# One sorted region per expert in a mixture-of-experts layer: 71 tiles in three lists, with finished tiles scattered back

### Which function is being tuned?

```python
# x: (16, 256, 128)
x = x + attention(layernorm(x))            # 16 heads of 8, rotary embedding, softmax
xf = layernorm(x).reshape(-1, 128)         # T = 4096 tokens
gates = sigmoid(xf @ Wg)                   # (T, 8)
vals, idx = top_k(gates, 2)
vals = vals / vals.sum(axis=-1, keepdims=True)
w = zeros((T, 8)).at[arange(T)[:, None], idx].add(vals)
shared = silu(xf @ Ws1) * (xf @ Ws3) @ Ws2
h = silu(einsum('td,edf->tef', xf, We1)) * einsum('td,edf->tef', xf, We3)
routed = einsum('tef,efd,te->td', h, We2, w)
x = x + ((shared + routed) / 3).reshape(x.shape)
```

### What was edited?

The groups become 8, 5 and 3 batches, and an expert now has one region in DRAM for all of them. Each group's rows are placed behind the rows of the groups before it, by running counts (`NEXT`). A list of tiles is drawn up after each group, of which the first two hold only tiles that are full already: 25, 20 and 26 tiles, together 71. Each scattered row carries, in a 129th word, its row number in the output. SyncE loads the tiles one by one into a ring of 16, at rows read from a list. GpSimd scatters each finished tile straight to its rows in token order with one indirect DMA, by that word. Afterwards SyncE fetches these rows with plain loads; all combines stand behind the tiles. The routing steps of the first group are spread over iterations 10 to 13 of the attention loop, and the DRAM buffers are no longer filled with zeros, apart from one block and the rows behind each region's end.

```diff
-GB = (6, 6, 4)
+GB = (8, 5, 3)
...
-GTX = max(GT)
-SLOTS = tuple(2 * t + NE - 1 for t in GT)
+FULL = tuple(2 * sum(GT[:g + 1]) - (NE - 1) for g in range(NG - 1)) + (2 * NT + NE - 1,)
+SLOTS = tuple(FULL[g] - (FULL[g - 1] if g else 0) for g in range(NG))
...
-TILE_GROUP = [g for g in range(NG) for _ in range(SLOTS[g])]
-TRI = 3
-TRIPLES = [(g, j, min(TRI, SLOTS[g] - j)) for g in range(NG) for j in range(0, SLOTS[g], TRI)]
-TILE_AT = [(k, m) for k, (_, _, n) in enumerate(TRIPLES) for m in range(n)]
+W = D + 1
+NOWHERE = 1 << 20
+T = NT * P
+REGION = T + P
+ZROWS = SLOTS[NG - 1] * P
+XROWS = ZROWS + NE * REGION
+RING = 16
 SH1 = 3
...
+            n, big = GT[g], GT[g] * NE
+            flat = XF[:, NB * S * 3 // 4:NB * S] if g == 0 else temps[:, 0:ROUTE_WORDS]
+            tiles_ = [flat[:, k * big:(k + 1) * big].rearrange("p (t e) -> p t e", t=n) for k in range(4)]
...
+            def load(i):
+
+                if i in SLOT0:
+                    g = SLOT0.index(i)
+                    sp.wait_ge(list_ok, g + 1)
+                    for k in range(2):
+                        sp.wait_ge(sc_st[g][k], 16 * GT[g])
+                    if g == NG - 1:
+                        sp.wait_ge(zero_st, 16 * len(ZERO_PARTS))
+                        sp.wait_ge(tail_st, 16 * NE)
+                if i >= RING:
+                    sp.wait_ge(ys_st[i % RING], 16 * (i // RING))
+                row = sp.value_load(TOFF[0:1, i:i + 1], min_val=0, max_val=XROWS - P)
+                sp.dma_start(XS[:, i % RING, :], xs[bass.ds(row, P), :]).then_inc(xs_ld[i % RING], 16)
+
+            def clear_tails():
+
+                sp.wait_ge(tail_ok, 1)
+                for e in range(NE):
+                    row = sp.value_load(TAIL[0:1, e:e + 1], min_val=0, max_val=XROWS - P)
+                    sp.dma_start(xs[bass.ds(row, P), :], ZT[:, :]).then_inc(tail_st, 16)
...
+            sp.wait_ge(sb_ok, NB * H)
+            for i in range(NTILES):
+                if i == SLOT0[NG - 1] - 12:
+                    clear_tails()
+                load(i)
...
+            def fetch(c):
+
+                if c == 0:
+                    sp.wait_ge(pv_ok, NB * G)
+                    for n in range(RING):
+                        sp.wait_ge(ys_st[n], 16 * len(range(n, NTILES, RING)))
+                if c * CT >= NY:
+                    sp.wait_ge(cb_ok, 2 * (c - NY // CT) + 2)
+                at = c * CT % NY
+                sp.dma_start(Y[:, at:at + CT, :, :], ys_v[:, c * CT:(c + 1) * CT, :, :]).then_inc(y_ld[c], 16)
...
+                sp.wait_ge(cb_ok, 2 * c + 2)
                 sp.dma_start(out_v[:, c * CT:(c + 1) * CT, :], X[:, c * CT:(c + 1) * CT, :]).then_inc(out_ok, 16)
 
+            for c in range(NY // CT):
+                fetch(c)
             for c in range(NCH):
                 store(c)
+                if c + NY // CT < NCH:
+                    fetch(c + NY // CT)
...
+            def scatter(g, k, lo, hi):
+
+                if lo == 0 and k == 0:
+                    pool.wait_ge(slot_ok, g + 1)
+                    pool.wait_ge(xn2_ok, sum(GB[:g + 1]))
+                    pool.wait_ge(zero_st, 16 * len(ZERO_PARTS))
+                for t in range(GT0[g] + lo, GT0[g] + hi):
+                    pool.indirect_dma_start(
+                        out=xs[:, :], in_=XN2[:, t, :], in_offset=None,
+                        out_offset=bass.IndirectOffsetOnAxis(ap=SLOT[:, t, k:k + 1].bitcast(mybir.dt.uint32), axis=0),
+                    ).then_inc(sc_st[g][k], 16)
...
+            def second_ids(g):
+
+                pool.wait_ge(sc_st[g][0], 16 * GT[g])
+                lo, hi = GT0[g], GT0[g] + GT[g]
+                pool.tensor_scalar(XN2_ID[:, lo:hi, D], cst[:, C_ID + lo:C_ID + hi], 1.0, None, ALU.add).then_inc(id_ok, 1)
+                pool.wait_ge(id_ok, g + 1)
+
+            def rows_back(i):
+
+                pool.wait_ge(tde_ok, i + 1)
+                pool.wait_ge(xs_ld[i % RING], 16 * (i // RING + 1))
+                row = XS_ID[:, i % RING, D:D + 1]
+                n = i - SLOT0[NG - 1]
+                if n >= 0:
+                    pool.wait_ge(back_ok, n + 1)
+                    row = BACK[:, n:n + 1].bitcast(mybir.dt.uint32)
...
+                    out=ys[:, :], in_=YS[:, i % RING, :], in_offset=None,
+                    out_offset=bass.IndirectOffsetOnAxis(ap=row, axis=0),
+                ).then_inc(ys_st[i % RING], 16)
...
-                        scatter(0, n)
+                if i == NB - 2:
+                    scatter(0, 0, 0, 13)
+                if i == NB - 1:
+                    scatter(0, 0, 13, GT[0])
+                    second_ids(0)
+                    scatter(0, 1, 0, 5)
+                if i == NB:
+                    scatter(0, 1, 5, 10)
...
-            for n in range(12, 2 * GT[0]):
-                scatter(0, n)
-            for g in range(1, NG):
-                scatter_ready(g)
-                for n in range(2 * GT[g]):
-                    scatter(g, n)
-
-            pool.wait_ge(pv_ok, NB * G)
-            for g in range(NG):
-                upto = sum(1 for a, _, _ in TRIPLES if a <= g)
-                for n in range(2):
-                    pool.wait_ge(ys_st[n], 16 * len(range(n, upto, 2)))
-                for n in range(2 * GT[g]):
-                    gather(g, n)
+            scatter(0, 1, 10, GT[0])
+            scatter(1, 0, 0, GT[1])
+            second_ids(1)
+            scatter(1, 1, 0, GT[1])
+            for i in range(NTILES):
+                rows_back(i)
+                if i % 2 and i // 2 < 2 * GT[2]:
+                    n = i // 2
+                    if n == GT[2]:
+                        second_ids(2)
+                    scatter(2, n // GT[2], n % GT[2], n % GT[2] + 1)
...
+                step(dve.tensor_tensor(filled, whole.rearrange("p (e o) -> p e o", o=1).broadcast_to([1, NE, NT]),
+                                       full.broadcast_to([1, NE, NT]), op=ALU.is_gt))
+                step(dve.tensor_reduce(whole, filled, op=ALU.add, axis=AX.X))
+                step(dve.tensor_tensor(fresh[:, lead:], whole, USED[:, :], op=ALU.subtract))
...
+                for k, (a, b) in enumerate(((fresh, ends), (ends, fresh), (fresh, ends))):
+                    step(dve.tensor_tensor(b[:, lead:], a[:, lead:], a[:, lead - (1 << k):lead + NE - (1 << k)], op=ALU.add))
+                step(dve.tensor_tensor(offset, USED[:, :], starts, op=ALU.subtract))
+                step(dve.scalar_tensor_tensor(offset, offset, float(P), base[0:1, :], op0=ALU.mult, op1=ALU.add))
...
+                step(dve.tensor_tensor(past, number, ends[:, lead:].rearrange("p (o e) -> p o e", o=1)
+                                       .broadcast_to([1, n, NE]), op=ALU.is_ge))
+                step(dve.tensor_tensor(hot, number, starts.rearrange("p (o e) -> p o e", o=1)
+                                       .broadcast_to([1, n, NE]), op=ALU.is_ge))
+                step(dve.tensor_reduce(line[:, 0:n], past, op=ALU.add, axis=AX.X))
+                step(dve.tensor_scalar(EID[:, rows], line[:, 0:n], float(NE - 1), None, ALU.min))
...
+                step(dve.tensor_tensor(hot, hot, past, op=ALU.subtract))
+                step(dve.tensor_reduce(whole, hot.rearrange("p j e -> p e j"), op=ALU.add, axis=AX.X))
+                step(dve.tensor_tensor(USED[:, :], USED[:, :], whole, op=ALU.add))
+                step(dve.tensor_tensor(hot, hot, offset.rearrange("p (o e) -> p o e", o=1).broadcast_to([1, n, NE]),
+                                       op=ALU.mult))
+                step(dve.tensor_reduce(line[:, 0:n], hot, op=ALU.add, axis=AX.X))
+                dve.tensor_tensor(TOFF[:, rows], line[:, 0:n], cst[0:1, C_FULL:C_FULL + n], op=ALU.add).then_inc(list_ok, 1)
...
                 reduce(1)
                 if gates:
                     norm_mean(stat2, mv2, mvs2)
-                routing = ROUTE_AT[i] if i in ROUTE_AT else None
-                if routing == 0:
+                if i == ROUTE_AT:
+                    route_gates(0)
+                if i == ROUTE_AT + 1:
+                    route_first_best(0, 0)
+                if i == ROUTE_AT + 2:
+                    route_first_best(0, 1)
+                    route_both(0)
+                if i == ROUTE_AT + 3:
+                    route_sums(0, range(2, TURNS[0]))
+                if i == NB - 1:
                     dve.wait_ge(lo_ok, NB)
                     dve.wait_ge(hi_ok, NB)
-                if routing is not None:
-                    route_top(routing)
-                if routing == 0:
-                    route_weights(routing)
+                    route_top(1)
                 if i == NB:
-                    dve.wait_ge(pv_ok, (NB - 2) * G)
-                    route_starts(1)
-                    route_slots(1)
-                    route_owners(1)
+                    tiles_ready(0)
+                    tiles_from(0)
                 reduce(2); reduce(3)
                 if front and not front_first:
```

(221 more changed lines are left out.)

176 lines of the change are left out of this document (42 added, 134 removed).

### What does the profiler show before the change?

How to read it: one execution, slowest core, us unless ns; L and a number is a source line. 1 busy time by engine, 2 the same in 40 slices (tenths; PEclk the granted TensorE clock), 3 DMA queues, 4 the chain that set the end, 5 groups by cost and what they waited for, 6 DMA issues and landing times. The chain is left out here.

```text
span 515.5 us, 11910 instructions
## 1 busy us (share of the span) xinstructions
PE 476.6 (92%) x3711; PEld 376.1 (73%) x3711; DVE 374.8 (73%) x919; ACT 300.4 (58%) x738; POOL 346.2 (67%) x567
## 2 busy tenths in 40 slices
PE   4589999999999999999999699598999999999994
PEld 3346777777777777777777466357999999999663
DVE  5388688888888788887888888246766568767446
ACT  2115668767776886787687468333555555555310
POOL 4695887688678767777885406777777277067771
PEclk9659999999999999999999899789999999999998
DMA  5442154323223322634232001113444455344532
GB/s 156 100 105 53 41 173 139 91 64 96 58 70 75 94 60 59 208 95 125 65 71 52 18 2 40 40 53 97 132 143 134 123 139 141 91 133 124 153 94 76
DMA packets 55917, 48.73 MB, mean 95 GB/s; under 512 B 7345, under 2 KB 50481, under 8 KB 55857
## 3 DMA queue, kind: packets, MB, share of 16 engines
q1 hardware_dynamic: 51760, 39.58, 28.4%
q0 software_dynamic: 4096, 8.40, 5.6%
HBM read 16.36 MB, written 17.43 MB: 66 GB/s over the span
## 5 line engine op out<-in xcount | busy, mean ns | idle before, releaser
L795 DVE TENSOR_REDUCE MX<-ps 128x2 f32<-128x512 f32 x256 | 169.4, 686 | 48.1 <-PE ps L1075 45.8
L513 ACT ACTIVATE PR<-ps 128x512 f32<-128x512 f32 x256 | 147.6, 601 | 65.1 <-PE ps L1093 63.5
L1075 PE MATMUL ps<-KZ,QK 96*128 96x512 f32 x256 | 119.3, 472 | 12.5 <-DVE MX L795 7.9
L1093 PE MATMUL ps<-QK,KZ 128*128 128x256 f32 x512 | 114.2, 307 | 0.5 <-ACT PR L513 0.4
L1093 PEld LDWEIGHTS ps<-QK,KZ 128*128 128x128 f32 x512 | 91.1, 191 | 29.9 <-issue 18.1
L389 POOL DMA_INDIRECT PR<-ys,SLOT x64 | 63.3, 990 | 42.8 <-DMA ys<-late 23.3
L1337 PE MATMUL ps<-tok,VX 128*128 128x128 f32 x680 | 90.0, 275 | 2.1 <-DVE VX L988 2.0
L420 POOL TENSOR_SCALAR KZ<-QK,cst 128x256 fp32r<-128x256 f32 x192 | 89.4, 488 | 0.0
L1337 PEld LDWEIGHTS ps<-tok,VX 128*128 128x128 f32 x680 | 82.6, 192 | 2.8 <-DVE VX L988 2.8
L373 POOL DMA_INDIRECT xs<-XN,SLOT x64 | 63.1, 986 | 19.5 <-issue 19.5
L1044 PE MATMUL ps<-PR,VX 128*32 128x256 f32 x1024 | 74.2, 385 | 1.3 <-ACT PR L513 0.9
(11 more groups left out here) (118 smaller groups left out, 636.6 us busy)
## 6 DMA issues: line engine op xcount, KB each, us to landing
QK<-HL SPq DMA_DIRECT2D x192, 64.0 KB, 2.0
HL<-xs SPq DMA_DIRECT2D x27, 192.0 KB
ys<-late SPq DMA_DIRECT2D x27, 192.0 KB
xs<-XF SPq DMA_DIRECT2D x8, 512.0 KB, 3.5
up_raw<-in_w_up SPq DMA_DIRECT2D x9, 256.0 KB, 2.9
out<-X SPq DMA_DIRECT2D x8, 256.0 KB, 2.9
QK<-QK SPq DMA_DIRECT2D x16, 96.0 KB, 2.2
xs<-XF SPq DMA_DIRECT2D x3, 448.0 KB, 3.9
```

The lines of the kernel that those rows point to most:

```text
L513: act.activation(PR[:, h % 8, :, :], ps[:, SB + (pb + h) % 3, :].rearrange("p (a t) -> p a t", a=TT), ACT.Exp, scale=SCALE).then_inc(ex_ok, 1)
L795: dve.tensor_reduce(MX[:, qt, 2 * hp:2 * hp + 2], ps[:, SA + u % 2, :].rearrange("p (h k) -> p h k", h=2), op=ALU.max, axis=AX.X).then_inc ...
L1075: mm(ps[:, SA + u % 2, :], QK[0:KA, pa, 0, g, qt * P:(qt + 1) * P], KZ[0:KA, pa, g, j:j + 2, :], start=True, stop=True).then_inc(sa_ok, 1)
L1093: last = mm(ps[:, SB + (pb + h) % 3, kt * S:(kt + 1) * S], KZ[:, pb, g, j, kt * P:(kt + 1) * P], QK[:, pb, 0, g, :], start=True, stop=True)
```

### How fast was the old version?

| what | value |
| --- | --- |
| time, median of 3 runs | 518.07 us (517.69 to 519.23) |
| the profiled execution, its own time | 517.29 us |
| its span in the profile | 515.5 us |
| TensorE matmuls, busy | 476.6 us (92%) |
| VectorE, busy | 374.8 us (73%) |
| ScalarE, busy | 300.4 us (58%) |
| GpSimd, busy | 346.2 us (67%) |
| TensorE matmuls busy, 365 to 485 us (tiles) | 118.58 of 120 us, granted clock 1.00 |
| TensorE matmuls busy, 325 to 335 us (end of attention) | 5.14 of 10 us, granted clock 0.73 |
| TensorE matmuls busy, 500 to 515 us | 8.32 of 15 us, granted clock 0.85 |
| indirect DMA on GpSimd, scatters (64) and gathers (64) | 0.99 us each on the engine |

### What did the forecast say?

TensorE was taken to bound the tiles, VectorE the added list steps and three tail chunks. The sum was 518.1 - 20.6 - 1 + 8 + 7 - 1 = 510.5 us, with a range of 503 to 518 us.

### Faster or slower?

New time over old: 1.0132, so slower.

The changed kernel takes 525.61 us (median of 4 runs, 524.3 to 527.07), the kernel before 518.65 us beside it (4 runs, 517.69 to 520.16). The ratio is 1.0132, with a 95% interval of 1.0093 to 1.0171: slower by 1.3%. The profiled executions have spans of 515.5 and 524.2 us, a difference of 8.7 us.

| stretch | before | after | difference |
| --- | --- | --- | --- |
| start to the first tile | 356.1 us | 362.5 us | +6.4 us |
| tiles (85, then 71) | 125.7 us | 121.5 us | -4.2 us |
| tail | 33.7 us | 40.2 us | +6.5 us |

The account below looks back on a forecast made before the run.

Parts of the forecast that it names:

- fourteen tiles fewer: Expert tiles behind the attention loop: TensorE bounds them at 1.47 us each, so 20.6 us go, plus about 1 us of waits.
- the way to the first tile: VectorE after the last attention batch: added list steps cost 8 us, spread routing gives back about 1 us.
- the tail: Behind the tiles: three chunks at VectorE's pace lose 1.5 us each, one more combine costs 2.3 us; together about 7 us.
- The step that failed: Tile returns on GpSimd: one indirect DMA of 0.99 us per tile, below TensorE's 1.47 us, so GpSimd should keep up.
- The strongest way to be slower: GpSimd's returns need 1.8 us a tile, the ring fills, tiles take 23 us longer, ending near 527 us; slower: chance 0.12.
- Some 26 small list steps: VectorE, between the last batch's row statistics and their means: at 0.25 us each they add 6.5 us.
- steps ahead of the last residual: List steps on the path to the first tile, ahead of the last residual: perhaps 1.5 us more.
- spreading the first group's routing over four iterations: In the attention loop: routing spread over four attention batches should give back about 1 us.
- one more combine at the end: At the very end of the tail: one more combine adds 2.3 us.

### Why was the prediction wrong?

The prediction was 510.5 us, faster by 1.5%; the kernel became slower by 1.3%, 525.61 us against 518.65 us. It added up three terms: 21.6 us less for fourteen tiles fewer, and about 7 us more each for the way to the first tile and for the tail, the stretch behind the last tile.

**The main cause: the returns of finished tiles on GpSimd starve the ring of loads.** The tiles are loaded into a ring of 16 buffers, and a buffer is loaded again only when GpSimd has sent the rows of the tile that was in it back to DRAM. The change leaves 71 tiles of 85, and at 1.47 us a tile about 21 us should have gone. The tiles gave back 4.2 us. With the returns of the first 45 tiles sent as plain stores from ScalarE's queue to consecutive rows, the tiles took 106.0 us instead of 121.5 us, and the kernel 510.64 us. So the term was right in what fewer tiles are worth (125.7 - 106.0 = 19.7 us), and 15.5 us of it were lost with the returns on GpSimd. Of these, 11.1 us are waits of TensorE for loads (11.5 us against 0.4 us), and some 2.3 us the lower clock behind the longest wait.

**The step that failed** is the sentence that GpSimd sends back one tile per indirect DMA, 0.99 us each, "below the 1.47 us of a tile, so it should keep up even with the last twelve scatters between". Three things were missing in it:

- 0.99 us is the mean busy time of one instruction, not the distance to the next. In the changed kernel's trace 0.30 us of issue follow each, and with the 0.97 us that most of them take they come every 1.27 us. The trace of the kernel before has nearly the same distance (scatters start at 333.41 and 334.67 us), so this could have been read.
- Between the returns stand the last twelve scatters, one to two tiles. That is three DMAs, 3.82 us, for two tiles, 1.91 us a tile against TensorE's 1.47 us, up to the last scatter at 420.78 us.
- The returns start late. Ten scatters of the second group, behind a wait of 1.65 us for the first choice's rows to land, are in GpSimd's order before the first return, which starts at 375.44 us; the first tile's rows were written from 366.1 us on.

Counted as a whole, GpSimd had from 362.1 us on ten scatters, 71 returns and twelve scatters to issue: 93 x 1.27 = 118 us by the measured distance, more than the 106.0 us that the tiles need by themselves. The sum is no bound on the tiles, as the returns may end up to 16 tiles behind them (115.4 us were measured with only SyncE's clears moved), but it leaves GpSimd no slack. How much each of the three costs, no run separates. Late landings come on top: with the clears moved, three of the returns that TensorE's waits go back to landed 3.1 to 4.3 us after their issue, against 2.4 us at the median.

The strongest way to be slower, as the prediction put it (1.8 us a tile, the ring fills, near 527 us), was this mechanism; it was given a chance of 0.12. That its number lies so near the measured 525.61 us is in part chance: it let all 71 tiles run at 1.8 us, while the returns came at 1.91 us a tile only up to 420.78 us, and the clears told next were not in it.

**What the prediction did not see at all** is the order on SyncE. The eight stores that clear the region ends stand between the loads 32 and 33 (counted from 0) and take 8.6 us there; the longest wait of TensorE, 8.5 us, ended on the load behind them. With them moved behind load 15, where SyncE waits for the first return anyway, the kernel took 517.77 us and the tiles 115.4 us, 6.1 us less. This is not a second loss beside the first: with the returns off GpSimd and the clears left in place, the transposes waited 0.4 us in all. The clears bite because the ring is already empty when they come: TensorE had waited for loads four times before the clears began at 410.93 us.

**The way to the first tile was right.** Some 26 small list steps between the statistics and the means of the last batch's norm were put at 6.5 us, steps ahead of the last residual at 1.5 us, with 1 us back from spreading the first group's routing over four iterations: 7 us. The 26 steps took 6.8 us (331.15 to 337.94 us), and the statistics before them came 1.2 us later. So the means came 7.8 us later than before (337.94 against 330.10 us), and the first tile 6.4 us later; where the other 1.4 us were taken up, no run shows. With the second group's list steps moved behind the means, the first tile started at 356.0 us again and the kernel took 519.6 us, 6.0 us less. That spreading gave only 0.35 us (the last normalisation starts at 326.17 us, before at 326.52 us).

**The tail was right.** In the tail, where the change puts every combine (VectorE's adding of a chunk's returned rows to the residual), VectorE was put at 6.7 us a chunk of the shared expert against TensorE's 5.2 us, with one more combine at the end: about 7 us. Two of VectorE's residuals, a chunk apart, stood 6.37 us from each other, and the tail grew from 33.7 to 40.2 us, by 6.5 us. With the work of five combines left out, in one run, the chunks ran at 5.22 us again and the tail took 36.0 us.

The three terms together are +6.4 - 4.2 + 6.5 = +8.7 us, the whole difference of the two profiled spans (the medians differ by 7.0 us); two were within 1 us of the forecast, the third was off by 17 us.

The Trainium skill bears on this in two places. "GPSIMD Engine Reference", section "Key points", names GPSIMD as the only option for indirect DMAs; no run here tried another engine for an indirect one. "Perfetto Trace Analysis", section "DMA Optimizations", says that balancing DMAs across the engines that can issue them may help where descriptor generation is the bottleneck. This case is in line with it, as the plain stores from ScalarE's queue brought 15 us (525.61 to 510.64 us), though only by giving up the placement of the rows.

### What carries over to other kernels?

Compare the starts of two instructions in a row on a queue, not the busy time of one, and add up everything that the engine must issue from the stage's start to its end, in its order: a return every 1.27 us looked faster than a tile every 1.47 us, but 93 such DMAs take 118 us, and 71 tiles 106 us. A ring hides a late and slow supplier only for a while: the 16 buffers here lasted for 20 tiles before the first wait. A one-off block in the queue that fills the ring belongs where that queue waits anyway: eight clears of 8.6 us cost 6.1 us of the tiles where the ring was empty, against their place in such a wait. Small steps on a few elements, 0.15 to 0.4 us each, go behind the instruction that the path waits for, not ahead of it; moving them there brought 6.0 us.

### What did the runs show of the hardware?

- In the changed kernel an indirect DMA of 128 rows from GpSimd costs the engine 0.96 to 0.97 us at the median and 0.30 us of issue, alike for rows of 129 words (scatters) and 128 words (the first 45 returns), and lands 2.3 to 2.4 us after its issue at the median. The last 26 returns took 1.13 us at the median, but 0.97 us with the plain stores in place of the first 45; no run shows why. A plain store of 128 rows of 128 words took ScalarE's queue 0.33 us at the median and landed after 1.7 us.
- A load whose row is read from a register shows 0.34 us on SyncE's queue, but sixteen of them took 17.55 us (in the kernel with the clears moved), 1.1 us each, with the reading of the register between. Such a queue is nearer to its limit beside tiles of 1.47 us than its busy row tells.
- After the 8.5 us of idle time on TensorE the granted clock was 0.50 of full speed from 422 to 427 us, the lower level of 1.2 GHz, and 1.00 again from 428 us. From the first up-projection behind the wait to that of the tile after next 427.85 - 422.63 = 5.22 us passed, where two later tiles, at the full clock and 1.45 us apart, take 2.90 us. So the wait cost 2.3 us more than its length.
